# Mixing neighbouring time steps as two products, one of them on ScalarE, in an RWKV block with routed experts

## The edit

The mixed input becomes `(1 - m) * x_prev + m * x`. ScalarE writes `m * x` into the tile that held the difference (`scale_x`, four activations of 128x512 for each of K, V and R), and VectorE adds `(1 - m) * x_prev` in the same instruction as before. The difference of 128x2048 on VectorE is gone. One tile holds the product of K, V and R in turn, in halves.

```diff
+            def scale_x(n, m, hp):
+                if isinstance(n, int) and n == 0:
+                    act.wait_ge(x_first[hp], 16)
+                    wait(act, mixed_f32, 2 * m - 1 + hp)
+                else:
+                    act.wait_ge(x_loaded, n * 16)
+                    act.wait_ge(mixed_f32, n * 6 + (2 * m - 1 + hp))
+                for h in range(2 * hp, 2 * hp + 2):
+                    ins = act.activation(scaled[:, h, :], xb[:, h, 1:], ACT.Copy, scale=vec[:, VEC_MK + m, h:h + 1])
+                ins.then_inc(x_scaled, 1)
...
                 if s.prev2:
                     norm(m2, 1)
+                if not s.last:
+                    scale_x(i + 1, K, 0)
+                    scale_x(i + 1, K, 1)
...
                 gate_r(i, 1)
                 if not s.last:
                     mix_hi(i + 1, K, 1)
+                    scale_x(i + 1, V, 0)
+                    scale_x(i + 1, V, 1)
                 if s.prev2:
                     move_turned(m2, 2)
                 reciprocal_guess(i, 0)
...
                 if not s.last:
                     mix_hi(i + 1, V, 0)
                     mix_hi(i + 1, V, 1)
+                    scale_x(i + 1, R, 0)
+                    scale_x(i + 1, R, 1)
                 gate_r(i, 2)
...
-                dve.wait_ge(x_loaded, n * 16)
-                dve.tensor_tensor(diff[:], xb[:, :, 1:], xb[:, :, 0:TB], ALU.subtract).then_inc(diffed, 1)
...
-                if not (isinstance(n, int) and n == 0 and m == K):
-                    dve.wait_ge(diffed, n + 2)
+                dve.wait_ge(x_scaled, n * 6 + (2 * m + hp + 1))
                 wait(dve, (k_filled, v_filled, r_filled)[m], n * CH)
                 for h in range(2 * hp, 2 * hp + 2):
-                    ins = dve.scalar_tensor_tensor(out=unsplit[m][:, LO, h, :], in0=diff[:, h, :],
-                                                   scalar=vec[:, VEC_MK + m, h:h + 1], in1=xb[:, h, 0:TB],
+                    ins = dve.scalar_tensor_tensor(out=unsplit[m][:, LO, h, :], in0=xb[:, h, 0:TB],
+                                                   scalar=prev_part[:, m, h:h + 1], in1=scaled[:, h, :],
                                                    op0=ALU.mult, op1=ALU.add)
...
+            dve.tensor_scalar(prev_part[:], vec[:, VEC_MK:VEC_MK + 3, :], -1.0, 1.0, ALU.mult, ALU.add)
```

More of the change, by code:

```diff
@@ L130, in build @@
         diff_at = cursor[0]
-        diff = place("diff", [P, CH, TB], F32)
+        scaled = place("scaled", [P, CH, TB], F32)
         xb_at = cursor[0]
@@ L149, in build @@
         wgs = place("wgs", [P, CH, EXPERTS], F32)
+        prev_part = place("prev_part", [P, 3, CH], F32)
         wdec = place("wdec", [P, CH], F32)
@@ L258, in build @@
         ident_zero, ident_ready, bo_loaded = sem("ident_zero"), sem("ident_ready"), sem("bo_loaded")
-        x_loaded, x_padded, diffed, mixed_f32 = sem("x_loaded"), sem("x_padded"), sem("diffed"), sem("mixed_f32")
+        x_loaded, x_padded, x_scaled, mixed_f32 = sem("x_loaded"), sem("x_padded"), sem("x_scaled"), sem("mixed_f32")
         mixed_hi, mixed_lo = sem("mixed_hi"), sem("mixed_lo")
@@ L784, in _ @@
             act.activation(wdec[:], vec[:, VEC_DECAY, :], ACT.Exp).then_inc(decay_exp, 1)
+            scale_x(0, K, 0)
+            scale_x(0, K, 1)
             for hp in range(2):
@@ L789, in _ @@
             mix_hi(0, K, 1)
+            scale_x(0, V, 0)
+            scale_x(0, V, 1)
             act.wait_ge(bo_loaded, 16)
@@ L795, in _ @@
             mix_hi(0, V, 1)
+            scale_x(0, R, 0)
+            scale_x(0, R, 1)
             act.wait_ge(w_loaded[R], 16)
@@ L987, in _, with pad @@
         def _(dve):
[L988 to L993, removed]
-                dve.wait_ge(x_loaded, n * 16)
-                dve.tensor_tensor(diff[:], xb[:, :, 1:], xb[:, :, 0:TB], ALU.subtract).then_inc(diffed, 1)
+            def pad(n, batch):
+                dve.wait_ge(mixed_f32, n * 6)
+                dve.memset(xb[:, :, 0:1], 0.0).then_inc(x_padded, 1)
+                dve.wait_ge(x_padded, batch + 1)
             def mix_matrix(n, m, hp):
-                if not (isinstance(n, int) and n == 0 and m == K):
-                    dve.wait_ge(diffed, n + 2)
+                dve.wait_ge(x_scaled, n * 6 + (2 * m + hp + 1))
                 wait(dve, (k_filled, v_filled, r_filled)[m], n * CH)
                 for h in range(2 * hp, 2 * hp + 2):
-                    ins = dve.scalar_tensor_tensor(out=unsplit[m][:, LO, h, :], in0=diff[:, h, :],
-                                                   scalar=vec[:, VEC_MK + m, h:h + 1], in1=xb[:, h, 0:TB],
+                    ins = dve.scalar_tensor_tensor(out=unsplit[m][:, LO, h, :], in0=xb[:, h, 0:TB],
+                                                   scalar=prev_part[:, m, h:h + 1], in1=scaled[:, h, :],
                                                    op0=ALU.mult, op1=ALU.add)
@@ L1146, in step @@
                 if not s.last:
-                    difference(i + 1, s.batch + 1 if s.half == 1 else None)
+                    if s.half == 1:
+                        pad(i + 1, s.batch + 1)
                     mix_matrix(i + 1, K, 0)
@@ L1220, in _ @@
             for hp in range(2):
-                half = slice(2 * hp, 2 * hp + 2)
                 dve.wait_ge(x_first[hp], 16)
-                dve.tensor_tensor(diff[:, half], xb[:, half, 1:], xb[:, half, 0:TB], ALU.subtract).then_inc(diffed, 1)
-                dve.wait_ge(diffed, hp + 1)
                 mix_matrix(0, K, hp)
```

## The computation

```python
x_prev = jnp.concatenate([jnp.zeros_like(x[:, :1, :]), x[:, :-1, :]], axis=1)
xk = x_prev + (x - x_prev) * tmk
xv = x_prev + (x - x_prev) * tmv
xr = x_prev + (x - x_prev) * tmr
k = jnp.einsum('bth,oh->bto', xk, Wk) + bk
v = jnp.einsum('bth,oh->bto', xv, Wv) + bv
r = jnp.einsum('bth,oh->bto', xr, Wr) + br
wkv = _wkv_scan(k, v, time_decay, time_first)
rwkv = jax.nn.sigmoid(r) * wkv
out = jnp.einsum('bth,oh->bto', rwkv, Wo) + bo
...
x = _layernorm(x + out)
x = _layernorm(x + ffn(x))      # 8 experts, the best one of each token, times its gate
```

## Where the time went without the edit

| quantity | value |
| --- | --- |
| time of one execution, median of 3 | 689.82 us |
| time of the profiled execution | 691.61 us |
| span of the profiled execution | 689.8 us |
| mean granted TensorE clock | 0.949 |
| TensorE matmul, busy | 609.5 us (88%) |
| VectorE, busy | 543.2 us (79%) |
| ScalarE, busy | 360.0 us (52%) |
| GpSimd, busy | 300.7 us (44%) |
| difference of neighbouring steps, L995, 7 times | 16.0 us |
| products and sums of the mixing, L1003, in the same stretch | 57.5 us |
| 261 to 318 us: TensorE, VectorE, ScalarE busy, of 57.0 us | 56.28, 54.16, 37.65 us |

### One profiled run, no edit

One profiled execution on the slowest core, in us unless ns is written; L12 is line 12 of the kernel. 1 busy time (PEld: TensorE's weight loads), 2 busy tenths in 40 slices (PEclk: granted clock), 3 DMA queues, 4 the chain that ended last, 5 costly groups with the idle time before them and its releaser, 6 DMA issues. The chain is left out here.

```text
span 689.8 us, 8320 instructions
## 1 busy us (share of the span) xinstructions
PE 609.5 (88%) x2326; PEld 404.2 (59%) x2327; DVE 543.2 (79%) x776; ACT 360.0 (52%) x648; POOL 300.7 (44%) x250
## 2 busy tenths in 40 slices
PE   0676888999999999999999999999349999999992
PEld 0455666676677777768668668655344444444440
DVE  7948899999999998999999998575573656656652
ACT  3346475486477467666656766533203444444441
POOL 4733544444443452551552552110073655566641
PEclk9889899999999999999999999999657999999997
DMA  8030010031031021022113003568002343334320
GB/s 302 5 122 1 0 62 0 2 107 61 15 108 62 15 93 60 30 71 81 30 39 115 31 31 122 174 217 339 34 19 89 120 131 123 117 128 136 113 102 5
DMA packets 26959, 58.84 MB, mean 85 GB/s; under 512 B 3824, under 2 KB 3824, under 8 KB 26804
## 3 DMA queue, kind: packets, MB, share of 16 engines
q1 hardware_dynamic: 20692, 39.90, 17.0%
q0 software_dynamic: 6240, 18.62, 8.4%
HBM read 41.72 MB, written 18.61 MB: 87 GB/s over the span
## 5 line engine op out<-in xcount | busy, mean ns | idle before, releaser
L873 POOL TENSOR_TENSOR mixed<-unsplit,mixed 128x1024 fp32r<-128x1024 f32 x44 | 104.4, 2394 | 133.8 <-ACT mixed L614 133.8
L588 PE MATMUL y_ps<-w_e,xgT 128*128 x312 | 143.1, 603 | 0.8 <-DVE yo L1358 0.3
L415 PE MATMUL kb<-mixed,w_kvr 128*128 128x512 f32 x384 | 98.2, 406 | 25.2 <-DVE mixed L1230 17.1
L415 PE MATMUL vb<-mixed,w_kvr 128*128 128x512 f32 x384 | 103.8, 422 | 14.5 <-DVE evn L1052 9.0
L415 PE MATMUL rb<-mixed,w_kvr 128*128 128x512 f32 x384 | 100.9, 412 | 5.2 <-DVE ee L1066 3.3
L433 PE MATMUL y_ps<-w_o,rw 128*128 128x512 f32 x224 | 100.6, 592 | 0.0
L415 PEld LDWEIGHTS kb<-mixed,w_kvr 128*128 128x128 f32 x384 | 73.4, 195 | 43.9 <-issue 16.7
L415 PEld LDWEIGHTS vb<-mixed,w_kvr 128*128 128x128 f32 x384 | 74.9, 199 | 36.7 <-DVE evn L1052 12.2
L588 PEld LDWEIGHTS y_ps<-w_e,xgT 128*128 128x128 f32 x312 | 56.9, 192 | 61.3 <-issue 60.8
L415 PEld LDWEIGHTS rb<-mixed,w_kvr 128*128 128x128 f32 x384 | 73.1, 192 | 27.8 <-issue 6.2
L883 POOL TENSOR_TENSOR ee<-ee,state 128x512 f32<-128x512 f32 x32 | 34.9, 1091 | 113.1 <-DVE state L1036 112.4
(11 more groups left out here) (170 smaller groups left out, 919.4 us busy)
## 6 DMA issues: line engine op xcount, KB each, us to landing
w_e<-w_experts SPq DMA_DIRECT2D x8, 1024.0 KB, 9.1
rows<-x SPq DMA_DIRECT2D x28, 256.0 KB, 2.6
x_rows<-rows SPq DMA_DIRECT2D x28, 256.0 KB, 2.1
xb<-xT SPq DMA_DIRECT2D x4, 1026.0 KB, 5.4
xb<-xT SPq DMA_DIRECT2D x3, 1024.0 KB, 5.2
w_raw<-w_square SPq DMA_DIRECT2D x2, 1024.0 KB, 10.6
b_all<-b_experts SPq DMA_DIRECT2D x1, 2048.0 KB, 16.1
xb<-xT SPq DMA_DIRECT2D x2, 512.0 KB, 5.5
```

The lines of the kernel that those rows point to most:

```text
L415: mm = pe.matmul(bank, w_kvr[m][:, a, h, o:o + P], mixed[m][:, bb, h, :], start=(k == 0), stop=(k == 3 * CH - 1))
L588: mm = pe.matmul(y_ps[:, parity, :], xgT[:, third, c, :], w_e[:, bass.ds(e, 1), c, :].rearrange("p u o -> p (u o)"), start=(c == 0), stop= ...
L873: pool.tensor_tensor(mixed[m][:, LO, 2 * hp:2 * hp + 2, :], unsplit[m][:, LO, 2 * hp:2 * hp + 2, :], mixed[m][:, HI, 2 * hp:2 * hp + 2, :] ...
```

## Measured

New time over old: 1.0114, so slower.

The changed kernel takes 698.8 us (median of 4, 698.33 to 699.45) against 689.81 us: a ratio of 1.0114 with a 95% interval of 1.0094 to 1.0134. By that ratio it is slower by 1.1%, some 8 us; the two medians lie 9.0 us (1.3%) apart, which the interval also holds, and the two profiled spans 7.8 us.

The account below looks back on a forecast made before the run. No engine was taken to bound a block alone; the handover between TensorE and VectorE sets a period of some 53 us. The sum 689.8 + 9.8 - 2 = 697.6 us gave a forecast of 697.5 us, range 690.5 to 703.5 us.

Parts of the forecast that it names:

- VectorE's saved difference brings nothing in the blocks: Mid-span blocks: 2.28 us off VectorE in seven blocks, 16.0 us, becomes waiting for the last K chunk, some 3.2 us.
- The late gate: Gate 2: R products delay its exponential, VectorE waits until about 292.7 us; 1.4 us per block, 9.8 us in seven.
- The products for V: ScalarE in each block: they delay a copy that TensorE's logits need by an estimated microsecond; not in the sum.
- The start gives 2 us: Start of the kernel: VectorE loses two half differences and ScalarE gains work; 2 us taken off.
- The strongest way to a faster time: Blocks: VectorE runs ahead and absorbs the late gate, gaining about 0.7 us each; about 685 us; chance of faster 0.13.

## Review

### Why the prediction was right in direction and size, and what in it was not

**The main cause.** The change put twelve products per block on ScalarE, 2.55 us for each four. Two of the three groups stand ahead of results that other engines wait for: those for V ahead of a copy that TensorE's logits need, those for R ahead of the exponential of gate 2 that VectorE needs. With both groups moved a few instructions back, and nothing else altered, the kernel took 0.9988 (0.9974 to 1.0002) of the time before instead of 1.0114. ScalarE had 57 us more to do in that kernel too (417.4 us busy against 360.0 us), so it is the place of the work and not its amount.

**VectorE's saved difference brings nothing in the blocks: right.** The prediction said that 2.28 us of work would become waiting for the last K chunk, and that this chunk is released by the step ahead of the difference, so it comes no sooner. (The mixing of K writes where that chunk is still read.) With the differences left out of the kernel before and nothing added, VectorE waited 3.15 us there instead of 0.95 us, and a block took 53.24 us where it took 53.20 us. The Trainium skill, "Perfetto Trace Analysis", section "Optimizing Scalar/DVE Operations", says that moving work to ScalarE may make sense where VectorE is saturated. VectorE was busy for 54.16 of 57.0 us in the middle of this kernel, and the piece that was moved still bought nothing, since it stood in front of a longer wait.

**The late gate costs 1.4 us in each of seven blocks, 9.8 us in all: mis-sized.** The prediction had the gate wait about 1.75 us for its exponential (290.95 to 292.7 us), less 0.35 us that VectorE would have waited later in any case. With only the products for R left at their early place, the blocks lost 2.48, 1.58, 0.67, 0.63, 0.62, 0.58 and 0.48 us, 7.0 us together. In the later blocks the wait at the gate was 1.39 us. What it displaced was more than the 0.35 us that the prediction allowed: the wait of 0.31 us for the last row sum went as well, and in a block 0.5 to 0.7 us were left. In the first block the gate waited 1.67 us for ScalarE before the change already and 4.11 us in the changed kernel, so nearly the whole of the products, 2.44 us, is lost. In the second block the new wait is 1.50 us, and no later wait is there that it could displace.

**The products for V: named, and left out of the sum.** The prediction gave them about a microsecond of delay for the copy and counted none of it. In the changed kernel the copy came 2.4 us later, and TensorE waited 0.64 us for it ahead of the logits, where it had not waited. With only those at their early place, the blocks that have logits lost 0.92, 0.88, 0.90, 0.89 and 0.82 us, and the first two, which have none, lost nothing. TensorE has no other idle time in the block in which to make up 0.8 us before VectorE waits for its last R chunk. In these five blocks this is the larger of the two costs.

**How the two add up.** Over the seven blocks the products for V alone cost 4.5 us and those for R alone 7.0 us; together 8.7 us and not 11.5. Both make VectorE late for the same stretch, one through the gate and one through TensorE's last R chunk, and about the larger shows: in each of the last five blocks 0.8 to 0.9 us alone (V), 0.5 to 0.7 us alone (R), and 0.8 to 0.9 us together. In the changed kernel VectorE stands 1.39 us at the gate and then finds the R chunk ready, where with R moved it waits 0.84 us for it; at the last row sum it still waits 0.18 us for TensorE, where with V moved it waits for nothing. The sum of 9.8 us was near 8.7 us by luck, because the gate was taken too high and the copy at nothing. That is also why each move alone gave back only part: in the blocks 4.2 us for R and 1.6 us for V, and 8.7 us for both.

**The start gives 2 us: right in sign, half the size.** It is measured from ScalarE's conversion of the second half of the first weights, which waits for their transfer in every execution, to VectorE's first scan. That took 24.47 us before (10.37 to 34.84 us), and 24.46 us in the kernel that only left the differences of the blocks out. In the changed kernel it took 23.47 us (9.69 to 33.16 us), and in the three kernels with moved products 23.46 us each. So the start gains 1.0 us; the other 0.68 us of the changed kernel's profiled execution came with weights that landed earlier. The sum of what was traced is 8.7 - 1.0 = 7.7 us, where the ratio of 1.0114 is 7.9 us and the medians differ by 9.0 us. With both groups moved this 1.0 us is all that the change leaves. Its ratio of 0.9988 is 0.8 us, but the interval (0.9974 to 1.0002) holds no change as well, so the gain is seen in the trace and not shown by the times.

**The strongest way to a faster time did not come about.** The prediction's rival was that VectorE, freed of 2.28 us, would run ahead and absorb the late gate, so that the blocks gain 0.7 us each; the first two blocks lost 2.44 and 1.77 us and the later ones 0.8 to 0.9 us each. The wait for the K chunk puts VectorE back on TensorE's schedule in each block, behind the point where it saved and ahead of the gate.

### What to carry to other kernels

Before work is taken off an engine, read the first wait behind it: if that wait is released by something that started earlier, the saved time becomes waiting, however busy the engine is. Before work is put on an engine with spare time, look where its gaps lie and who waits for the next result; here 2.55 us at one place cost up to 2.4 us and a few instructions further on nothing. Two delays that meet at the same later wait don't add, so moving one of them back shows less than its own cost: test both together as well.

### What the runs showed of the hardware

In the start VectorE's two-input instructions on SBUF take far longer while GpSimd runs: two mixings begun at 10.24 us took 5.55 us together, where two cost 1.42 us just before. Timeline of VectorE before the change, and of GpSimd:

```profile
7.65 1.42 DVE L1003 SCALAR_TENSOR_TENSOR unsplit<-diff,vec,xb 128x512 f32<-128x512 f32 x2
8.98 1.22 DVE L1223 TENSOR_TENSOR diff<-xb 128x1024 f32<-128x1024 f32 x1
10.24 5.55 DVE L1003 SCALAR_TENSOR_TENSOR unsplit<-diff,vec,xb 128x512 f32<-128x512 f32 x2
```

```profile
10.15 5.09 POOL L932 TENSOR_TENSOR w_kvr<-w_raw,w_kvr 128x1024 fp32r<-128x1024 f32 x2 [6.35 <-ACT w_kvr L787]
```

In the changed kernel the K mixing is nearly done when GpSimd begins at 9.47 us, and takes 2.74 us for all four. The two subtractions behind it now run beside GpSimd instead and take 4.72 us, where they took 2.43 us before, so part of the gain is given back:

```profile
7.09 2.74 DVE L1025 SCALAR_TENSOR_TENSOR unsplit<-xb,prev_part,scaled 128x512 f32<-128x512 f32 x4 [3.24 <-ACT scaled L621]
11.72 4.72 DVE L1251 TENSOR_TENSOR mixed<-unsplit,mixed 128x1024 fp32r<-128x1024 f32 x2 [1.89 <-ACT mixed L627]
```

The Trainium skill, "SBUF — State Buffer", section "Who interferes with whom", says that a VectorE instruction with two SBUF inputs contends with a GpSimd instruction that reads SBUF; by its section "Summary: rules for kernel authors" the one that issues second is fully blocked until the first finishes. The trace agrees: the mixing starts 0.09 us behind GpSimd, and the 4.13 us that the two mixings took beyond 1.42 us fit into GpSimd's 5.09 us.
